# A new order of the same steps on every engine of a six-block megakernel

## The chip, the cores and the metric

The kernel runs on one core of a Trainium2 chip. It issues to five engines: TensorE (PE, with its weight loads listed as PEld), VectorE (DVE), ScalarE (ACT), GpSimd (POOL) and SyncE (SP), which here issues all DMAs. The metric is the device time of one execution in microseconds (us). Less is better.

## The reference

512 tokens (16 batches of 32) of width 128 pass through six blocks, each a residual `x = x + block(layernorm(x))`:

1. a cross attention with 16 heads, in which each of the 32 queries of a batch sees only its own 16 of 512 context tokens;
2. an RWKV block: three projections of time-shifted tokens, a scan over time, a sigmoid gate, an output projection;
3. a feed-forward part with a shared and eight routed experts, top 2 by `sqrt(softplus(logits))`;
4. a full cross attention, 16 heads, 32 queries over 512 keys in each batch, with a mask and a softmax;
5. a linear attention (`relu + 0.001`) with a GELU feed-forward part, both with layer norms;
6. a mixture of 16 experts, top 1, with a capacity of 32 slots.

## The kernel before, in words

All is float32. Inputs come in a few large DMAs; everything else stays on the core. The work is cut in *streams*. Each engine has one Python generator per stream (`local`, `projections`, `small_stages`, `scores`, `turns`, `outputs`, ...), and each `yield` ends one *step*: some waits on semaphores and then the instructions behind them. The streams are:

- **L**: block 1. 16 pieces of context are projected to keys (L1258), multiplied with queries on DVE (L707), summed over heads (L1247), turned into probabilities, and weighted with the context (L1280, copied by ACT at L504). L1289 ends a half (8 batches) of it.
- **P**: keys and values of block 4, 32 projections (L1219, L1223), copied out by ACT (24) and DVE (8, L748, L750).
- **a** and **b**: blocks 2 and 3 and the queries of block 4, for the first and for the second half of the tokens (`small_stages(0)` and `(1)`): long serial chains of small steps over PE, ACT, DVE and POOL. On DVE, b3 is the residual (L684, after PE's b1), b8 to b11 the time mixes (L779, L784), b12 to b25 the scan, the gate and two reciprocals (L793 to L835).
- **S**, **T**, **V**: block 4. On PE each of 16 S steps computes the scores of a batch in four units (L1390); DVE takes each unit's minimum under the mask (L939) and ACT its exponentials (L567), so DVE and ACT have 64 S steps. T turns a unit around (four transposes on PE, L1404), and ACT (40, L578) or DVE (24, L950) copies it out. V multiplies it with the values (L1420), and DVE picks the heads out (L966, L964).
- **c** and **d**: block 5 and the gate of block 6 for either half; **d** ends with the experts of block 6 and the store. PE's c13 and c14 are the first GELU layer (L1522), c15 the second (L1528, L1535), d4 a transpose of the normalized second half (L1189), d5 three projections of it (L1203, L1462); ACT's c11 is the GELU (L605) and d1 the copy behind d4 (L474).
- **G**: on PE alone, a matmul whose result nobody reads (L1634), a filler.

An engine works through its steps strictly in the order of its row of the table `TURNS`, read by `run`: `S2 b T` stands for two steps of S, one of b, one of T. A step whose semaphore has not come holds all that stands behind it on that engine, also if that could run. The table is written out in the source; nothing on the chip chooses. Below, a letter and a number name a step: DVE's b12 is the twelfth step of b on DVE. A turn of a stream that is used up does nothing.

What each step waits for is in the generators and the same whatever the table says. Those that matter here:

- PE's b1 (L1298) waits for ACT's L22 (L508), the copy behind PE's L43 (L1289).
- PE's S2, S3, S4 wait for all minima of the batch before (`s1_min`, four DVE S steps each).
- PE's T waits for the unit's exponential and for the copy two units earlier; copies from the ninth unit on wait for the V step that frees their buffer (eight buffers, L576, L948).
- DVE's b18 (a scan, L812) waits for ACT's b6 and b7 (L534), these for DVE's b16 and b17; b19 (L816) for POOL's b4 (L427).
- POOL does a11 and a12 (the masked queries, L402; S1 waits for a11), and b3, b4, b5 (L424, L427, L430 and L433: products for DVE's second scan).
- d6 on DVE (L987), then PE's d3 (L1446) and DVE's d7 to d13 lead from V16 to d4.

```
for turn in TURNS[engine].split():
    for _ in range(int(turn[1:] or 1)):
        next(streams[turn[0]], None)
```

Of the kernel before, what the change touches and what calls it, by code (L numbers as in the profile page):

```python
# [11 lines left out]
P = 128  # L12
# [40 lines left out]
def columns(pack):  # L53

    at, out = 0, {}
    for name, n in pack:
# [10 lines left out]

TURNS = {
# [5 lines left out]
    "DVE": (  # L74
# [5 lines left out]
    "ACT": (  # L80
# [3 lines left out]
    "POOL": (  # L84
        "a L2 a4 b a5 b a2 b10 c4 d2 c d3 ")}


class Shifted:
# [1649 lines left out]
```

## Time and profile before

| | us |
|---|---|
| median of the runs (242.47 to 242.64) | 242.55 |
| the profiled execution | 244.06 |
| its span, first to last instruction | 242.30 |

The span is what the views below show. All their times are from its start. A matmul in float32 is two instructions in the trace, a transpose one; their ends are modelled, so PE counts as busy a little beyond what it works. "Idle" of an engine is time in no instruction of it.

### The profile page before, as it was taken

Reading aid. Unit: us, or ns where it says so; the run is one execution under the profiler, and the core shown is the slowest. Engines: PE = TensorE matmul, PEld = TensorE weight load, DVE = VectorE, ACT = ScalarE, POOL = GpSimd, SP = SyncE. Lnnn points to the kernel's source line nnn. Section 1 sums busy time; section 2 is a strip of 40 time slices with the busy share of each in tenths; the row PEclk is TensorE's granted clock in tenths of the full one; section 3 lists DMA queues with packets and bytes.
Section 4 is the critical chain, followed back from the end, with each engine's and each line's share of the span. In section 5 each row is a group of like instructions: output and inputs, shape, how many; then the busy total and the mean of one; then the engine's idle time right before and its main releaser. Section 6 shows DMA issues by size and latency. Waiting matters only on the chain.

```text
span 242.3 us, 5273 instructions
## 1 busy us (share of the span) xinstructions
PE 221.8 (92%) x1992; PEld 155.6 (64%) x1992; DVE 177.3 (73%) x507; ACT 131.9 (54%) x289; POOL 35.3 (15%) x55
## 2 busy tenths in 40 slices
PE   7899999999999997759999998989999979897995
PEld 6332695475887873446665765767667677687495
DVE  2474735999974389998788688998989947824772
ACT  2204661264587046975999977979858361133030
POOL 3020000032231051322040230020000221201000
PEclk9999999999999999998999999999999999999999
DMA  6999959400000000005200420000007999200001
GB/s 190 408 434 447 410 187 222 99 3 0 4 0 0 3 0 1 3 0 127 49 0 4 116 62 3 0 3 1 3 0 262 429 430 397 94 0 0 3 3 43
DMA packets 2905, 26.88 MB, mean 111 GB/s; under 512 B 448, under 2 KB 704, under 8 KB 1344
## 3 DMA queue, kind: packets, MB, share of 16 engines
q1 hardware_dynamic: 2880, 26.54, 30.2%
q8 instruction: 16, 0.26, 0.4%
q14 instruction: 9, 0.07, 0.1%
HBM read 26.28 MB, written 0.26 MB: 110 GB/s over the span
## 4 chain that ended last, share of the span: by engine, by line
PE 58%; DVE 21%; issue 10%; ACT 6%; DMA 3%; POOL 1%; SPq 0%; POOLq 0%; DVEq 0%; ACTq 0%
PE bank L1219 6%; PE bank L1280 6%; DVE ctx_sb L939 6%; PE bank L1258 6%; PE bank L1404 5%; PE bank L1390 5%; PE bank L1223 4%; DMA ctx_sb<-ctx 3%; DVE work_sb L950 2%; ACT ctx_sb L567 2%; PE bank L1247 2%; PE bank L1363 2%; PE bank L1203 2%; PE bank L1625 2%; PE bank L1289 2%
## 5 line engine op out<-in xcount | busy, mean ns | idle before, releaser
L567 ACT ACTIVATE ctx_sb<-ctx_sb,small_sb 128x512 f32<-128x512 f32 x64 | 45.9, 720 | 12.0 <-DVE small_sb L939 11.9
L939 DVE CUSTOM_DVE_ANT_0 ctx_sb<-bank,mask_sb 128x512 f32<-128x512 f32 x64 | 41.7, 685 | 3.3 <-PE bank L1390 3.3
L1404 PE MATMUL bank<-early_sb,ctx_sb 128*128 128x128 f32 x256 | 37.7, 284 | 6.0 <-ACT work_sb L578 3.4
L1404 PEld LDWEIGHTS bank<-early_sb,ctx_sb 128*128 128x128 f32 x256 | 28.4, 143 | 17.6 <-ACT ctx_sb L567 11.5
L376 POOL TENSOR_TENSOR rstd_sb<-veps_sb,minus_half_sb 128x2 f32<-128x2 f32 (+1 forms) x15 | 10.8, 723 | 129.6 <-DVE veps_sb L659 129.6
L578 ACT COPY work_sb<-bank 128x512 f32<-128x512 f32 x40 | 22.2, 575 | 3.9 <-PE bank L1404 3.9
L1390 PE MATMUL bank<-k_sb,work_sb 32*128 32x512 f32 x128 | 18.2, 639 | 3.3 <-DVE small_sb L939 3.0
L707 DVE SCALAR_TENSOR_TENSOR work_sb<-bank,early_sb,work_sb 128x512 f32<-128x512 f32 x16 | 11.9, 747 | 9.4 <-PE bank L1258 8.9
L1420 PEld LDWEIGHTS bank<-work_sb,v_sb 128*32 128x32 f32 x512 | 13.0, 109 | 7.5 <-issue 3.8
L1223 PEld LDWEIGHTS bank<-late_sb,ctx_sb 128*128 128x128 f32 x128 | 15.3, 191 | 3.8 <-issue 3.7
L1420 PE MATMUL bank<-work_sb,v_sb 128*32 128x128 f32 x512 | 17.3, 276 | 0.4 <-DVE work_sb L950 0.4
L1223 PE MATMUL bank<-late_sb,ctx_sb 128*128 128x128 f32 x128 | 16.5, 279 | 1.0 <-DVE v_sb L750 1.0
L950 DVE COPY work_sb<-bank 128x512 f32<-128x512 f32 x24 | 16.4, 682 | 1.0 <-PE bank L1404 1.0
L1219 PE MATMUL bank<-ctx_sb,early_sb 128*128 128x512 f32 x32 | 16.3, 614 | 0.7 <-DMA ctx_sb<-ctx 0.7
L485 ACT ACTIVATE k_sb<-bank,early_sb 128x512 f32<-128x512 f32 x12 | 8.2, 685 | 15.3 <-PE bank L1219 15.2
L1258 PE MATMUL bank<-ctx_sb,early_sb 128*128 128x512 f32 x32 | 15.7, 607 | 0.4 <-DVE work_sb L707 0.2
L487 ACT COPY v_sb<-bank 128x512 f32<-128x512 f32 x12 | 7.0, 584 | 13.8 <-PE bank L1223 13.8
L504 ACT COPY work_sb<-bank 128x512 f32<-128x512 f32 x16 | 9.2, 583 | 7.0 <-PE bank L1280 7.0
L567 ACT ACTIVATION_READ_ACCUMULATOR ctx_sb<-ctx_sb,small_sb 128x1 f32 x64 | 12.3, 192 | 0.0
L316 DVE TENSOR_TENSOR work_sb<-bank,early_sb 128x512 f32<-128x512 f32 x16 | 10.2, 678 | 1.3 <-PE bank L1267 1.3
L474 ACT ACTIVATE lnT_sb<-bank 128x256 f32<-128x256 f32 (+1 forms) x7 | 2.9, 415 | 15.1 <-PE bank L1189 15.1
L1258 PEld LDWEIGHTS bank<-ctx_sb,early_sb 128*128 128x128 f32 x32 | 5.2, 189 | 8.1 <-issue 8.0
(264 smaller groups left out, 400.9 us busy)
## 6 DMA issues: line engine op xcount, KB each, us to landing
k_sb<-moe_w SPq DMA_DIRECT2D x1, 4096.0 KB, 13.6
ctx_sb<-moe_w SPq DMA_DIRECT2D x1, 4096.0 KB, 17.3
ctx_sb<-ctx SPq DMA_DIRECT2D x3, 1024.0 KB, 15.7
late_sb<-late SPq DMA_DIRECT2D x1, 2966.5 KB, 21.8
mask_sb<-ctx_tok SPq DMA_DIRECT2D x1, 2048.0 KB, 14.4
v_sb<-ctx_tok SPq DMA_DIRECT2D x1, 2048.0 KB, 27.8
mask_sb<-mask SPq DMA_DIRECT2D x4, 512.0 KB, 8.0
mask_sb<-mask SPq DMA_DIRECT2D x8, 256.0 KB, 4.5
```

Source lines behind the costliest of these rows:

```text
L567: s.activation(sc[u % NSC], sc[u % NSC], ACT.Exp, bias=smin[:, u:u + 1], scale=-1.0, accum_out=rsum[:, u:u + 1]).then_inc(sig("p1_ready"), 1)
L578: s.copy(pt[j % NPT], bank[TB[j % 2]][:, :]).then_inc(sig("pT_act"), 1)
L707: v.scalar_tensor_tensor(prod[c % HB].rearrange("p (q j) -> p q j", j=LOCAL), bank[c % 2][:, :].rearrange("p (q j) -> p q j", j=LOCAL), wt ...
L939: v.tensor_tensor_reduce(sc[u % NSC], bank[SB[u % GROUPS]][:, :], mask[:, KEYS * b:KEYS * (b + 1)], MASK_BIG, 3e38, ALU.add, ALU.min, smin ...
L950: v.tensor_copy(pt[j % NPT], bank[TB[j % 2]][:, :]).then_inc(sig("pT_dve"), 1)
L1219: last = mm(dst[:, :], wt("wk1"), ctx[:, KEYS * b:KEYS * (b + 1)], start=True, stop=True)
L1223: last = mm(dst[:, P * k:P * (k + 1)], ctx[:, at:at + P], wt("wv1"), start=True, stop=True)
L1258: mm(bank[c % 2][:, :], wt("wk0"), ctx[:, KEYS * c:KEYS * (c + 1)], start=True, stop=True).then_inc(sig("k0_ps"), 1)
L1280: last = mm(bank[c % 2][:, P * k:P * (k + 1)], ctok[h][:, at:at + P], mix[c % NE][:, P * k:P * (k + 1)], start=True, stop=True)
L1390: mm(bank[SB[g]][:, :], qc[b][r, :], k1[r, KEYS * b:KEYS * (b + 1)], start=True, stop=True)\
L1404: last = nc.tensor.transpose(bank[TB[u % 2]][:, P * k:P * (k + 1)], sc[u % NSC][:, P * k:P * (k + 1)], wt("ident"))
L1420: last = mm((bank[OB2][r, 0:P] if b == BATCH - 1 else bank[OB1][r, at:at + P]), vkey[:, b, k, r], pt[(GROUPS * b + g) % NPT][:, P * k:P * ...
```

## The change

Every row of `TURNS` is replaced. Each stream keeps all of its steps and their order; what changes is how the streams interleave on each engine. The new rows also hold one turn more of each stream than it has steps, which does nothing. Of the fillers G, the table before has 30 turns and the new one 25 (the change's own short description speaks of 40; the table and the trace show 30).

The moves that count below, read off the two rows of each engine:

- PE: L13 ahead of P2. L43 and b1 come ahead of a12 to a16 (before: L43 after a13, b1 after a16); b2, b3, b4 come between a14 and P27 (before: b4 after T1). S4 ahead of T10 and T11, b5 between T7 and T8 (before: both T10 and b5 ahead of S4). V5 moves from after b12 to after T24, V9 from after T38 to after T42. At the end c13 stands ahead of V16 and c15 ahead of d4.
- DVE: b3 to b11 stand between a46 and a54 (before: b3 behind a52, b11 behind a57); b12 to b18 ahead of S1, b19 to b22 among S4, P8, S5 and T1, b23 to b25 around S9 (before: b12 behind S4 and the rest spread up to S12). In the tail d15 goes after c29, c30 and c31 ahead of d16, d25 to d27 ahead of c33.
- ACT: b2 to b7 ahead of S1 (before: b2 behind S1, b7 behind S5).
- POOL: b2 ahead of a9, b3 between a11 and a12, d1 ahead of c4.

```diff
@@ -67,22 +67,25 @@
 
 TURNS = {
     "PE": (
-        "L2 P L10 P L P5 L P L8 P L2 a L2 P L3 a L2 a3 L P L P8 L a P L2 P L a L a L a L2 P2 a L P a P a2 L "
-        "a3 b P3 a P a b P2 S b P S T b T4 S V T5 b T S V T2 b T b T S T V b V T b T S T b T b S b V b3 T2 S "
-        "T4 b V T b T3 S V T2 c S T2 V T2 S T2 V T2 c T2 S V T2 c T2 S V T2 c T2 c S V T2 c T c T2 c T S V c "
-        "T2 S c T2 c V T2 V T2 c V c d2 c d G6 d c d4 G3 d G2 d c d c G5 c G d G2 d6 G d G2 d2 G4 d G4 d19 "),
+        "L2 P L11 P5 L P L8 P L2 a L2 P L a L2 a3 P L P L P L2 P5 a P2 L P2 L3 a L a L a L P L2 a L a P b P "
+        "a3 b a2 P b P b P a P a P2 S P2 T S T4 S V T2 b T2 S T2 V T b T b T S T V P b S T2 b V b T b S b T b "
+        "T b2 T2 S T2 V b T2 b V T2 S T2 V T2 S T a V T2 S T2 c T2 c T2 S T V2 T c S T2 c T V T2 c T S V c T2 "
+        "c T2 S T c T2 L c V T2 c S b c T2 V T V T c T2 c V c d3 c d G2 d4 G2 d G d c d c G8 d c d6 G5 d3 V "
+        "G2 d G5 d6 T d11 c d S d2 "),
     "DVE": (
-        "L19 a L a L a L5 a2 L a L a L a L2 a4 L2 a6 L a L a3 L a L a2 L a P L a L a b a b a L2 a L4 a P a9 P "
-        "a4 P a7 b a b a b P b a P b a2 b4 P S4 P b S2 b T b3 S b S b T b2 S b S b S b2 T b S T b4 S2 b S T S "
-        "b6 S2 b T b S b S b2 V b V b V2 T b S2 b S2 b2 S2 b2 S2 b2 T b2 S2 T b S T S b c b c2 T c2 S4 T S2 T "
-        "S2 V4 S T c S3 T c2 T c3 S2 c2 S2 T S4 T c2 T c S2 V S2 c V T V c V c T S4 c2 T S c S2 c S c T c2 d2 "
-        "c T d3 V8 d9 c d c d c d5 c d c d2 c d c d c d c4 d c6 d39 "),
+        "L25 a3 L a4 L2 a L a4 L2 a6 L2 a5 L a L a2 L3 P a2 L2 a2 L3 a L a2 P a3 L b a L a3 P b a6 b3 a2 b2 a "
+        "P a b2 a b a2 b a b P a b3 P a2 b2 P b S4 b2 P b S b T S3 b2 S T b S2 b S b T b2 S T S b S2 b4 T b2 "
+        "S4 b4 S b2 T b a S b S b S P V2 b2 T b2 S V S V S2 b2 T b2 S2 b T S2 b2 T c2 S2 T S2 c T c S4 V T V "
+        "c V S V T c S3 c T c3 S c S2 c S T S c T c2 S3 T c S3 c T V2 S c T V S2 c V T c S c S c T S c3 S c "
+        "S2 c T d3 T V b V3 d V d V3 d4 V d5 c2 d c2 d6 c d6 c3 d c9 d11 c d3 S d8 c d12 L d T d5 "),
     "ACT": (
-        "L2 P3 L P4 a P L8 P L P a4 P a3 P2 L P5 L2 P L a L2 a5 L2 P a3 L P L P a P b P S b2 S2 T b S T S b3 "
-        "T S4 T2 S2 T S T S2 T b S T S b T b2 S b2 S T S b2 S b T2 S7 T S T S2 T b S2 T3 S2 T S2 T S3 T2 S2 T "
-        "S T S2 T S2 T2 S c T S3 T S2 T c4 S2 T2 S2 T2 S3 T S2 T2 S3 T2 c6 d c d c d13 "),
+        "L2 P2 L P3 L a L5 P L3 P2 a2 P a P a4 P5 L P3 L2 a L2 a2 L a2 L P a L2 a2 L a P b P b3 P a b3 P2 S3 "
+        "T S2 T S T S3 T2 S T S3 T S b S T S b2 T b T L S b2 S2 b3 T S4 T2 S2 T S2 T S b S T S3 T2 S T2 b S3 "
+        "T S2 T S T S2 T2 S3 T S2 c T S T S2 T2 S T c4 S3 T S T S2 P T S2 T2 a S3 T2 S4 T c T c5 d c d c d3 c "
+        "d10 T d "),
     "POOL": (
-        "a L2 a4 b a5 b a2 b10 c4 d2 c d3 ")}
+        "L a L a5 b L a2 b a3 b a b7 a b2 c3 d c d c d4 b c ")}
+
 
 
 class Shifted:
```

## Rows read from the trace of the kernel before

**Rows 1.** Shares of the chain that ended last, by engine (the page).

```profile
PE 58%; DVE 21%; issue 10%; ACT 6%; DMA 3%; POOL 1%; SPq 0%; POOLq 0%; DVEq 0%; ACTq 0%
```

**Rows 2.** Busy time in stretches: length, busy per engine (instructions), clock, DMA.

```profile
10.00:82.00 72.00, 71.54 (x428) 44.99 (x427) 48.77 (x107) 32.66 (x61) 9.94 (x15) 1.00 0.46 166
...
92.70:113.40 20.70, 14.63 (x146) 10.09 (x146) 19.62 (x53) 14.60 (x38) 5.13 (x6) 0.92 0.08 20
113.40:188.90 75.50, 71.50 (x844) 49.60 (x840) 65.81 (x201) 64.77 (x157) 9.39 (x10) 1.00 0.18 52
188.90:242.30 53.40, 46.08 (x482) 37.28 (x482) 31.38 (x111) 13.45 (x26) 4.26 (x7) 1.00 0.35 149
```

**Rows 3.** The same view, of two stretches inside the second of these.

```profile
92.70:106.90 14.20, 9.81 (x94) 6.55 (x94) 14.20 (x38) 11.88 (x32) 3.82 (x4) 1.00 0.01 1
...
107.90:111.40 3.50, 2.80 (x16) 2.50 (x16) 2.97 (x9) 0.95 (x3) 0.00 (x0) 0.51 0.00 0
```

**Rows 4.** Two groups of PE instructions by line: busy us, mean ns.

```profile
L1404 PE MATMUL bank<-early_sb,ctx_sb 128*128 128x128 f32 x256 | 37.7, 284 | 6.0 <-ACT work_sb L578 3.4 <-DVE work_sb L950 2.2 <-ACT ctx_sb L567 0.3
...
L1634 PE MATMUL bank<-early_sb 128*128 128x128 f32 x60 | 8.8, 283 | 0.0
```

**Rows 5.** Timeline from 82 to 84, PE and DVE: start us, us.

```profile
82.59 0.61 PE L1203 MATMUL bank<-following_sb,o_sb 128*128 128x128 f32 x4
...
83.65 0.41 DVE L684 TENSOR_TENSOR x_tok_sb<-bank,xb_tok_sb 128x256 f32<-128x256 f32 x1
```

**Rows 6.** Timeline from 92 to 112, DVE and PE: start us, us.

```profile
92.78 0.68 DVE L939 CUSTOM_DVE_ANT_0 ctx_sb<-bank,mask_sb 128x512 f32<-128x512 f32 x1
...
101.42 0.70 DVE L812 TENSOR_TENSOR_SCAN mask_sb<-mask_sb 128x264 f32<-128x264 f32 x1
...
108.69 0.69 DVE L939 CUSTOM_DVE_ANT_0 ctx_sb<-bank,mask_sb 128x512 f32<-128x512 f32 x1
...
111.32 1.14 PE L1390 MATMUL bank<-k_sb,work_sb 32*128 32x512 f32 x8
```

**Rows 7.** Groups of DVE instructions from 92.7 to 109.4: busy us, mean ns.

```profile
L939 DVE CUSTOM_DVE_ANT_0 ctx_sb<-bank,mask_sb 128x512 f32<-128x512 f32 x12 | 7.9, 685 | 0.0
...
L793 DVE TENSOR_TENSOR_SCAN mask_sb<-mask_sb 128x264 f32<-128x264 f32 x1 | 0.7, 693 | 0.0
L797 DVE SCALAR_TENSOR_TENSOR mask_sb<-mask_sb,late_sb 128x256 f32<-128x256 f32 x1 | 0.5, 481 | 0.0
```

**Rows 8.** Timeline around POOL instructions, DVE and POOL: start us, us.

```profile
45.97 1.28 DVE L784 SCALAR_TENSOR_TENSOR mask_sb<-mask_sb,late_sb 128x256 f32<-128x256 f32 x3
...
89.51 2.75 DVE L784 SCALAR_TENSOR_TENSOR mask_sb<-mask_sb,late_sb 128x256 f32<-128x256 f32 x3
...
89.22 2.36 POOL L402 TENSOR_TENSOR work_sb<-work_sb,late_sb 128x256 f32<-128x256 f32 x2 [2.43 <-DVE work_sb L927]
...
100.47 0.42 DVE L808 TENSOR_TENSOR mask_sb<-mask_sb 128x256 f32<-128x256 f32 x1
...
100.47 1.01 POOL L424 TENSOR_TENSOR mask_sb<-mask_sb 128x256 f32<-128x256 f32 x1 [8.89 <-ACT mask_sb L530]
```

**Rows 9.** Timeline from 190 to 202, in order of start.

```profile
190.07 1.08 PE L1420 MATMUL bank<-work_sb,v_sb 128*32 128x128 f32 x32 [0.36 <-DVE work_sb L950]
...
191.08 1.13 PE L1522 MATMUL bank<-lnT_sb,late_sb 128*128 128x256 f32 x4
...
196.52 1.06 ACT L605 ACTIVATE mask_sb<-mask_sb 128x1024 f32<-128x1024 f32 x1
...
197.47 0.59 PE L1189 MATMUL bank<-early_sb,xn_tok_sb 128*128 128x128 f32 x2 [1.35 <-DVE xn_tok_sb L672]
...
198.09 0.56 ACT L474 ACTIVATE lnT_sb<-bank,late_sb 128x256 f32<-128x256 f32 x1 [0.51 <-PE bank L1189]
...
198.34 1.95 PE L1535 MATMUL bank<-late_sb,mask_sb 128*128 128x128 f32 x16
...
200.13 1.06 PE L1203 MATMUL bank<-late_sb,lnT_sb 128*128 128x128 f32 x8
```

## The prediction

> **What bounds the kernel now.** I read the chain that ended last first: PE has 58% of it, DVE 21%, ACT 6% [rows 1]. PE leads, but not alone. For a change that removes no work the question is where PE stands idle, so the next view is busy time by stretch [rows 2]. From 10 to 82 PE is busy 71.54 of 72.00 us: no order of the same steps can gain more than half a microsecond there. From 92.7 to 113.4, where block 4 starts beside the end of b's scan, it is idle 20.70 - 14.63 = 6.1. From 113.4 to 188.9, the long run of S, T and V, it is idle 4.0. The last 53.4 us are one serial chain (block 5 of the second half, then the experts) with 7.3 us idle and fillers besides.
>
> The stretch from 92.7 is the one to look into [rows 3]. From 92.7 to 106.9 DVE is busy 14.20 of 14.20 us while PE does 9.81: DVE is the bound there, and in no other of these stretches is it so full. Behind it, from 107.9 to 111.4, the granted clock is 0.51, the lower of its two levels (1.2 GHz), after PE had been idle 4.4 of 14.2 us. What PE did in those 3.5 us takes about half at the full level, so the fall costs up to 1.7.
>
> **The sum.** It is made as a difference against the profiled span of 242.30; what lies around it (244.06 for that execution) is not touched. The difference is then taken from the median of the runs, 242.55. No step is added or removed but five filler turns, 8.8 / 30 = 0.29 us of PE each [rows 4]. Before and after they stand in waits of the tail, five or fewer together where PE waits for DVE; value 0, bounds -0.3 (one of them in the way before) and +1.5 (the waits shorter than the five that now stand together).
>
> *10 to 82.* L13 ahead of P2 gives block 1's first softmax a step of about 1 us, but P2 is then owed later, and with PE full the stretch ends when its work is done. Value 0, bounds -0.5 and +1 (+ is slower).
>
> *82 to 113.4, b ahead of S1.* PE's b1 starts at 82.59, behind a12 to a16, P24 and P25; DVE's b3 waits for it and starts at 83.65 [rows 5]. In the new order b1 passes these, some 6 to 7 us of PE work, so I place b3 near 77, where DVE has little to do (48.77 busy in the 72 us up to 82). What matters is the stretch behind S1. DVE begins S1 at 92.78 and ends S12 at 109.38 [rows 6], 16.6 us almost without a gap: twelve S of 0.685 that overlap a little, a few copies, and fourteen steps of b [rows 7]. Seven of these, b12 to b18, now stand ahead of S1: two scans of 0.70, three fused operations of 0.48 and two plain ones of 0.42 [rows 6 to 8], 3.7 us; b26 (0.42) comes in. So S1 to S12 takes 16.6 - 3.7 + 0.4 = 13.3 us. Does S1 keep its start? DVE has 3.7 us more ahead of it, but b3 to b9 (about 2.8) are done while it idled, and the three time mixes need not 2.75 us but the 1.28 of the first half [rows 8], 1.5 less: S1 is not later for want of DVE. So S12 ends near 106.1.
>
> PE's S4 needs S12. Before, T10, b5 and T11 stood between, at the low clock, and S4 began at 111.32 [rows 6]. Now b5 is earlier and T10 and T11 are behind S4, so S4 begins near 106.3: 5.0 earlier, less 1.2 for the two T (37.7 / 64 = 0.59 each [rows 4]) still owed. Of the 3.8 I take 3.5, since b18 and b19 now wait on ACT and POOL at close quarters. Bounds: 0, and 6.1 + 1.7 = 7.8 gained, if all of PE's idle time and the low clock went.
>
> *113.4 to 188.9.* PE's b8 to b15 run ahead of the T beside them, so that b's waits fall in time that S and T fill. At most the 4.0 us of idle time can go [rows 2]. Against it, V5 and V9 stand later: ACT's T26 and DVE's T16 need V9, which gives their buffer free, and ACT may sit there for S12, T42 and V9, 1.14 + 0.59 + 1.08 = 2.8 us [rows 4, 6, 9]. Bounds 4.0 gained and 2.8 lost. ACT has 10.7 us idle in the stretch, and takes most of that hold out of these; I take 1.7 gained, a little under half of the idle time.
>
> *188.9 to the end.* Before, d4 ran at 197.47, its copy d1 was done at 198.65, and d5 began only at 200.13, since c15 (from d4's end at 198.06 to 200.29, 2.2 us) stood between: 1.5 us lost [rows 9]. Now c15 goes first. It needs the GELU, which ended at 197.58, 6.5 after c13's start. c13 now leads V16 by one step of about 1.0 instead of following it by as much, so counted from V16's start the GELU ends at +5.5, c15 at +7.7, d4 at +8.3, d1 at +8.9, and d5 starts near +9.0 against 200.13 - 190.07 = +10.06: 1.0 gained. d15, c30 and c31 ahead of d16 and d25 to d27 ahead of c33 are a few tenths against each other. Bounds: 1.5 gained, all that d5 lost; and 1.5 lost, if the GELU is as late as before against V16 (+7.5): then d5 starts at +11.0 and c13 has held V16 for half a microsecond. I take 1.0, by c13's place.
>
> Sum: 0 + 3.5 + 1.7 + 1.0 = 6.2 us. 242.55 - 6.2 = **236.4 us**, 2.5% less. A measurement of this kernel can tell about 2%, that is 4.85 us, from no change: the bounds are 237.7 and 247.4.
>
> **The rivals.**
>
> *The lead is given back.* DVE (65.81 of 75.50) and ACT (64.77) are nearly as full as PE (71.50) in the run of S, T and V [rows 2]; a lead won by 113.4 is kept only if that loop doesn't stall elsewhere, and V9 is such a place. If the stretch keeps its 75.5 us, the one before gives 2.5 and the tail 0.8, the time is 239.3. For it: three engines within 7 us of each other. Against: the new order there is close to the old one.
>
> *b holds S1 (the slower side).* DVE's S1 now stands behind b18, which goes through ACT twice; S1 had no such wait. From b3 (83.65) to the end of b18 (102.1) the old order took 18.5 us [rows 5, 6]. If b1 can't come earlier, because PE's L43 waits for the last copies of block 1 among the expert steps on ACT, S1 begins near 102.1 instead of 92.8, and all of the 9.3 falls on what follows: 236.4 + 9.3 = 245.7. It decides once S1 begins later than 92.8 + 6.2 = 99.0. Against it: b1 would have to lose all that the moves give it.
>
> *POOL's port.* POOL's a11, b3, a12, b4 and b5 now come one after another while DVE does b16 to b21. Under L402 three time mixes took 2.75 us instead of 1.28, a collision of 1.5; but L808, begun with L424, took 0.42 [rows 8]. Two such collisions on a full DVE cost 3.0: 239.4. The Trainium skill (SBUF — State Buffer, Who interferes with whom) says that a VectorE instruction with two SBUF inputs and a GpSimd instruction that reads SBUF exclude each other, and that the later of the two waits out the whole of the earlier. The 2.75 agrees; the 0.42 fits only if L808 came first. By that rule each of b16 to b21 is exposed.
>
> *The clock falls again.* With fewer fillers and c15 held for the GELU, or around T2 to S3, PE may be idle enough for another 3.5 us at the lower level: 1.7 lost, 238.1. For it: the fall at 107.9 came after idle time [rows 3]. Against: the 1.35 us ahead of d4 [rows 9] brought none. The Trainium skill (TensorE: Matmul & The Clock Gate, What's actually happening) has it that the slow level is the default and activity lifts it; this case's one fall agrees.
>
> **How the numbers follow.** Forecast 0.52 (own range 233.5 to 238.5), lead given back 0.24, port 0.09, clock 0.08, b holds S1 0.07. The range is 233.4 to 241.2. Its low end, 9.1 gained, is 5.0 + 2.6 + 1.5: the second stretch without what T10 and T11 owe, two thirds of the idle time of the third, all of d5's loss. Its high end lies 1.8 above the three rivals at 238.1, 239.3 and 239.4, for two of them together. Left out are the slower rival and the tails of the bounds, about 0.15. Faster by over 2% needs 237.7: most of the forecast and a part of the clock's case, 0.56. Slower by over 2%: b holding S1 by more than 11 us, 0.05. Within: 0.39.
>
> **What would show it.** In the new profile DVE's b18 should end before its S1, S1 begin at 92 to 94, the run from S1 to S12 take about 13.3 us, and PE's S4 begin near 106. The low clock in the middle should be gone. PE's last T should come 4 to 7 us before 188.9. In the tail c15 should stand ahead of d4, and d5 start within 9.5 us of V16. The main step is wrong if S1 begins after 96, the third if the last T is less than 3.5 us earlier, and the tail's if d4 waits for c15 by more than 1 us.

## The result and the profile after

The new order takes 236.6 us (median of 11 runs, 234.8 to 237.6) against 242.9 (10 runs, 242.3 to 248.9): the ratio is 0.972, with a 95% interval of 0.968 to 0.976. The forecast was 236.4. The profiled execution took 236.25 with a span of 234.50, 7.80 less than the 242.30 of before.

Lines are numbered 3 higher than before (L942 is the old L939). The chain that ended last, from the page, has the engines of [rows 1], with more PE and less DVE:

```profile
PE 62%; DVE 14%; issue 12%; ACT 7%; POOL 2%; DMA 1%; POOLq 0%; DVEq 0%; ACTq 0%
```

Busy time by stretch of the changed kernel. The second stretch now runs from DVE's S1 to PE's T12, the third from there to the end of T64, the same events that bound the stretches of [rows 2]:

```profile
10.00:82.00 72.00, 71.35 (x426) 45.99 (x425) 51.46 (x116) 31.91 (x60) 10.06 (x16) 0.98 0.45 163
92.00:108.20 16.20, 13.64 (x152) 9.45 (x152) 16.17 (x48) 13.58 (x34) 5.01 (x6) 1.00 0.19 45
108.20:183.10 74.90, 73.80 (x847) 52.67 (x844) 64.90 (x203) 64.94 (x157) 8.59 (x8) 0.95 0.16 49
183.10:234.50 51.40, 44.74 (x470) 35.65 (x469) 31.43 (x108) 12.78 (x25) 4.84 (x7) 1.00 0.37 155
```

The first number is the length, the next PE's busy time. Set against [rows 2]:

- *Up to S1.* It begins on DVE at 92.00, 0.78 earlier [rows 6]. PE is still full from 10 to 82.
- *S1 to T12.* 16.2 us in place of 20.7. PE's idle time fell from 6.1 to 2.6, its busy time by 1.0: the low clock behind 107.9 [rows 3] is gone. DVE is busy 16.17 of 16.20, so it is still the bound.
- *T12 to T64.* Only 0.6 shorter, 74.9 for 75.5. Two things hide in it: PE's idle time fell from 4.0 to 1.1, but its busy time, for the same work, rose from 71.5 to 73.8, and the clock column says why (0.95 for 1.00).
- *T64 to the end.* 51.4 for 53.4, 2.0 less.

The sum is 0.7 + 4.5 + 0.6 + 2.0 = 7.8. Timeline rows of DVE and PE of the changed kernel, which answer to [rows 5, 6]:

```profile
75.01 0.42 DVE L687 TENSOR_TENSOR x_tok_sb<-bank,xb_tok_sb 128x256 f32<-128x256 f32 x1 [0.95 <-PE bank L1206]
...
89.62 0.48 DVE L808 SCALAR_TENSOR_TENSOR mask_sb<-mask_sb,small_sb 128x256 f32<-128x256 f32 x1
90.13 0.73 DVE L811 TENSOR_TENSOR mask_sb<-mask_sb 128x256 f32<-128x256 f32 x1
...
91.38 0.69 DVE L815 TENSOR_TENSOR_SCAN mask_sb<-mask_sb 128x264 f32<-128x264 f32 x1
92.00 0.66 DVE L942 CUSTOM_DVE_ANT_0 ctx_sb<-bank,mask_sb 128x512 f32<-128x512 f32 x1
...
104.38 0.68 DVE L942 CUSTOM_DVE_ANT_0 ctx_sb<-bank,mask_sb 128x512 f32<-128x512 f32 x1
...
105.12 1.14 PE L1393 MATMUL bank<-k_sb,work_sb 32*128 32x512 f32 x8 [0.38 <-DVE small_sb L942]
```

b3 (L687) begins at 75.01, the scan b18 (L815) ends against S1 (the first L942), S12 (104.38) ends 13.1 us after S1 began, and S4 on PE follows at 105.12.

The clock is the other half. Two stretches of the changed kernel, clock in the third column from the right:

```profile
79.30:82.70 3.40, 3.40 (x19) 3.40 (x18) 2.05 (x5) 0.38 (x1) 0.00 (x0) 0.50 0.00 0
123.60:130.50 6.90, 6.90 (x29) 5.85 (x28) 3.31 (x11) 4.02 (x11) 0.00 (x0) 0.51 0.01 4
```

That is three times 3.4 us at 1.2 GHz where the profiled execution of before had one, and PE was busy throughout.

The tail, which answers to [rows 9]:

```profile
182.93 1.04 PE L1525 MATMUL bank<-lnT_sb,late_sb 128*128 128x256 f32 x4
183.97 1.08 PE L1423 MATMUL bank<-work_sb,v_sb 128*32 128x128 f32 x32
188.30 1.06 ACT L608 ACTIVATE mask_sb<-mask_sb 128x1024 f32<-128x1024 f32 x1
189.41 2.05 PE L1538 MATMUL bank<-late_sb,mask_sb 128*128 128x128 f32 x16 [1.00 <-ACT mask_sb L608]
191.29 0.38 PE L1192 MATMUL bank<-early_sb,xn_tok_sb 128*128 128x128 f32 x2
191.71 0.56 ACT L477 ACTIVATE lnT_sb<-bank,late_sb 128x256 f32<-128x256 f32 x1 [2.36 <-PE bank L1192]
192.33 1.16 PE L1206 MATMUL bank<-late_sb,lnT_sb 128*128 128x128 f32 x8 [0.21 <-ACT lnT_sb L477]
```

c13 (182.93) is ahead of V16 (183.97), the GELU ends at 189.36, c15 stands ahead of d4, and d5 (192.33) comes 8.36 us behind V16, where it came 10.06 behind.

Executions of one kernel differ in how many stretches they spend at the lower clock; each run's record has its mean clock, and one stretch of 3.4 us takes 0.007 off it. Times are therefore also compared at the same mean clock (us, number of runs in brackets; runs at a lower mean clock than 0.979 are left out):

| | 1.000 | 0.993 | 0.986 | 0.979 |
|---|---|---|---|---|
| old order | 242.3-242.8 (19) | 243.6-244.0 (2) | 244.3-245.7 (11) | 245.2-247.7 (4) |
| new order | | 234.8 (1) | 235.4-236.0 (3) | 236.3-237.2 (7) |
| new to T14, then old | 238.5 (1) | 239.2-239.4 (2) | 241.4 (1) | 241.5-243.0 (5) |
| new to b11, then old | 240.8 (2) | 242.6-242.7 (2) | 243.5-243.7 (2) | 244.0-244.1 (2) |
| old to 112 us, then new | | 237.0-238.8 (3) | 240.0 (1) | 241.0 (1) |
| old to 170 us, then new | | 241.4-241.8 (2) | 242.5-243.0 (3) | |
| old to T64, then new | 241.9-242.3 (3) | 243.5 (1) | 243.5-245.3 (3) | |
| new, c15 behind d4 | | | 237.5-238.3 (2) | 238.8-239.4 (2) |
| new, V5 and V9 early | | 236.3 (1) | 237.9 (1) | 238.3-238.4 (2) |

### The profile page after: what moved, and what is told of

Same layout as the page of the kernel before. It is cut to its first block, busy times and chain, and to the rows that moved or that the text cites. A ratio compares the mean times of both kernels' runs of the same rounds, so it can differ in the third digit from the quotient of the medians.

```text
span 234.5 us, 5254 instructions
## 1 busy us (share of the span) xinstructions
PE 221.4 (94%) x1982; PEld 157.3 (67%) x1982; DVE 176.1 (75%) x507; ACT 131.7 (56%) x289; POOL 34.2 (15%) x55
## 4 chain that ended last, share of the span: by engine, by line
PE 62%; DVE 14%; issue 12%; ACT 7%; POOL 2%; DMA 1%; POOLq 0%; DVEq 0%; ACTq 0%
PE bank L1407 10%; PE bank L1283 6%; PE bank L1222 6%; PE bank L1393 6%; PE bank L1261 4%; PE bank L1423 4%; DVE ctx_sb L942 3%; PE bank L1206 2%; ACT ctx_sb L570 2%; PE bank L1628 2%; PE bank L1292 2%; PE bank L1618 2%; PE bank L1602 2%; PE bank L1192 1%; PE bank L1366 1%
## 5 line engine op out<-in xcount | busy, mean ns | idle before, releaser
L570 ACT ACTIVATE ctx_sb<-ctx_sb,small_sb 128x512 f32<-128x512 f32 x64 | 45.8, 720 | 2.5 <-DVE small_sb L942 2.4
L942 DVE CUSTOM_DVE_ANT_0 ctx_sb<-bank,mask_sb 128x512 f32<-128x512 f32 x64 | 41.7, 682 | 4.8 <-PE bank L1407 3.2
L581 ACT COPY work_sb<-bank 128x512 f32<-128x512 f32 x40 | 22.8, 577 | 8.5 <-PE bank L1407 6.5
L1226 PEld LDWEIGHTS bank<-late_sb,ctx_sb 128*128 128x128 f32 x128 | 15.9, 192 | 3.4 <-issue 3.1
L507 ACT COPY work_sb<-bank 128x512 f32<-128x512 f32 x16 | 9.3, 584 | 7.2 <-PE bank L1283 7.0
L570 ACT ACTIVATION_READ_ACCUMULATOR ctx_sb<-ctx_sb,small_sb 128x1 f32 x64 | 12.3, 192 | 0.0
```

The costliest lines, as they stand in the source:

```text
L570: s.activation(sc[u % NSC], sc[u % NSC], ACT.Exp, bias=smin[:, u:u + 1], scale=-1.0, accum_out=rsum[:, u:u + 1]).then_inc(sig("p1_ready"), 1)
L581: s.copy(pt[j % NPT], bank[TB[j % 2]][:, :]).then_inc(sig("pT_act"), 1)
L942: v.tensor_tensor_reduce(sc[u % NSC], bank[SB[u % GROUPS]][:, :], mask[:, KEYS * b:KEYS * (b + 1)], MASK_BIG, 3e38, ALU.add, ALU.min, smin ...
L1226: last = mm(dst[:, P * k:P * (k + 1)], ctx[:, at:at + P], wt("wv1"), start=True, stop=True)
```

## The experiments

Kernels of two orders are made in this way: all that one order begins before a point of its own trace, then the rest in the other's order.

```python
early = first[engine][:n]      # up to its last step that began before the point
order = early + [s for s in second[engine] if s not in early]
```

**The lead alone** (new up to T14 on PE, then old).

> The new order up to T14 on PE (what it begins in its first 111 us), then the old order to the end. If the gain is made ahead of T15 and the rest of the new order only keeps it, the time is 242.9 less 5 to 6, about 237.4, and PE's T15 begins near 112.7. If the new order of the long run of S, T and V is what keeps that lead (the old one would give it back, as in the first rival), less than 3.5 us remain: over 239.4. The clock should fall once before b1's stage ends, near 79, as in the changed kernel, and not near 123, since the old order has steps of S and T between the eight-row steps b11 to b13.

Measured: 0.988 (0.982 to 0.994), median 241.7, because most executions fell two or three times in the clock; 238.5 at full clock (one execution), 4.1 below the old order. That lies between the two cases of the expectation. T15 began at 112.30 and no fall came near 123; one came at 79. So the lead is worth 4.1 at full clock (4.2 to 4.8 at 0.993). The old middle neither gives it back nor adds to it: from T15 to the end of T64 this kernel takes 71.8 us,

```profile
112.30:184.10 71.80, 68.21 (x820) 47.48 (x820) 62.76 (x190) 61.03 (x147) 9.33 (x9) 1.00 0.15 46
```

and the old order 71.9 (116.95 to 188.89).

**Which half of the lead** (new up to DVE's b11, then old).

> The new order for what it begins in its first 85 us (b1 to b11 early, on every engine), the old one behind that, so b12 to b18 stand among the scores again, on ACT and POOL too. If b12 to b18 ahead of S1 are what shortens the run from S1 to S12, that run takes 16.6 us again, S1 is up to 1 us earlier, and 0.5 to 1.5 us remain of the lead: 241.1 to 242.1 at full clock. If the early b1 alone makes the lead, the time is that of the kernel with the new order up to T14: 238.5 at full clock.

Measured: 0.997 (0.991 to 1.002); 240.8 at full clock. Of the 4.1 at full clock the new order of the first 85 us, with b1 to b11 early, makes 1.8 (S1 begins 2.1 us earlier than in the old order, more than the 1 us expected), and what follows it up to T14, with b12 to b18 ahead of S1, the other 2.3. Its timeline on DVE, S1, b18 (L815) and S12:

```profile
90.64 0.69 DVE L942 CUSTOM_DVE_ANT_0 ctx_sb<-bank,mask_sb 128x512 f32<-128x512 f32 x1 [1.25 <-PE bank L1393]
...
99.29 0.70 DVE L815 TENSOR_TENSOR_SCAN mask_sb<-mask_sb 128x264 f32<-128x264 f32 x1
...
106.56 0.68 DVE L942 CUSTOM_DVE_ANT_0 ctx_sb<-bank,mask_sb 128x512 f32<-128x512 f32 x1
```

From 90.64 to 107.24 is 16.6 us again, as in the old order, against 13.1 with b18 ahead.

**The scan behind the scores, a first attempt.**

```diff
-DVE   a b a b P a b3 P a2 b2 P b S4 b2 P b S
+DVE   a b a P a P a2 P S4 b9 P b S
-ACT   P b P b3 P a b3 P2 S3 T S2 T S
+ACT   P b P b3 P a b P2 S3 T S b2 S T S
-POOL  a b a b7
+POOL  a2 b8
```

> The new order with the scan of b put back behind the first scores: DVE's b12 to b18 behind S4, ACT's b6 and b7 behind its S4, POOL's b3 behind a12; b1 to b11 stay early. If it is b12 to b18 ahead of S1 that shortens the run from S1 to S12, this run takes 3.7 us longer than its 13.1 us and S4 on PE begins 2.5 to 4 us later against b1, as S1 itself comes 1 us earlier: 239 to 240. If only the early b1 counts, the time is that of the changed kernel, 236.6.

Measured: 1.015 (1.006 to 1.024), 247.3, far outside both. The move left ACT's b5 (L533) ahead of ACT's first scores, and it needs b15, now behind S4 on DVE:

```profile
94.96 0.63 ACT L533 ACTIVATE mask_sb<-mask_sb 128x512 f32<-128x512 f32 x1 [8.27 <-DVE mask_sb L805]
...
98.78 0.72 ACT L570 ACTIVATE ctx_sb<-ctx_sb,small_sb 128x512 f32<-128x512 f32 x1
```

ACT's S1 (L570) waited until 98.78, PE's S4 until 115.64. It shows what one step out of place costs on an engine that works in order, and nothing of the question; the run above answers that.

**The middle and the tail without the lead** (old up to 112.4 us, then new).

> The old order for all that it begins in its first 112.4 us (up to S4 and V2), the new one behind that. At a clock of 0.993: if the new order of the long run gains by itself (b8 to b15 in time that S and T fill, V5 and V9 later), it adds 2.1 to 3.2 us to the 2.4 of the last 70 us: 238.5 to 239.5. If its gain needs b to be ahead already, only the 2.4 remain: 241.6.

Measured: 0.977 (0.969 to 0.986); 237.0, 237.1 and 238.8 at a clock of 0.993. The new middle gains by itself, and more than was expected: with the last 70 us 4.8 to 7.0 against the old order at that clock. The lead's 4.2 to 4.8 and these make 9 to 11.8, where the new order has 8.8 to 9.2: between nothing and about 3 us are won by either, and are not won twice. Three executions that differ by 1.8 at one mean clock don't say how much it is.

**The last 70 us, and the tail alone** (old up to 170 us, and up to T64, then new).

> The old order for all that it begins in its first 170 us, the new one behind that. Against the kernel that took the new order only behind T64, c9 to c12 and DVE's c15 to c27 now also follow the new order. If c13 held V16 there because c12 came late, V16 now begins within 1.5 us of T64 and d5 within 8.5 us of V16: 1.6 to 2.1 us faster than before at the same clock, 240.6 to 241.0 at full clock. If the tail's gain needs more of the new middle, under 0.6 us: over 242.

> The old order up to T64 on PE, then the new one (c13 ahead of V16, c15 ahead of d4, 25 fillers). If the tail's gain is c15's place, the time is 242.9 less 1.6 to 2.0, about 241.1, and d5 begins within 8.6 us of V16. If the 2 us seen in the changed kernel come from what the streams had done before T64, less than 0.6 remain: over 242.3.

Measured: the first 0.994 (0.988 to 1.000), about 2.2 below the old order at the same clock; the second 1.000 (0.995 to 1.005), 0.5 below at full clock, the second case of its expectation. From the tail alone, c12 (L1192), its copy, c13 and V16, and d5:

```profile
187.65 0.59 PE L1192 MATMUL bank<-early_sb,xn_tok_sb 128*128 128x128 f32 x2 [0.22 <-DVE xn_tok_sb L668]
188.27 0.56 ACT L477 ACTIVATE lnT_sb<-bank,late_sb 128x256 f32<-128x256 f32 x1 [0.66 <-PE bank L1192]
188.89 1.13 PE L1525 MATMUL bank<-lnT_sb,late_sb 128*128 128x256 f32 x4 [0.66 <-ACT lnT_sb L477]
189.95 1.08 PE L1423 MATMUL bank<-work_sb,v_sb 128*32 128x128 f32 x32
...
198.37 0.82 PE L1206 MATMUL bank<-late_sb,lnT_sb 128*128 128x128 f32 x5 [0.21 <-ACT lnT_sb L477]
```

c15's place does what it should, d5 is 8.42 behind V16. But c12 came behind T64, so c13 waited for its copy and held V16, which began 3.1 us after T64 began instead of 1.8. With c9 to c12 in the new order as well:

```profile
186.69 0.38 PE L1192 MATMUL bank<-early_sb,xn_tok_sb 128*128 128x128 f32 x2
...
188.09 1.04 PE L1525 MATMUL bank<-lnT_sb,late_sb 128*128 128x256 f32 x4
...
189.13 1.08 PE L1423 MATMUL bank<-work_sb,v_sb 128*32 128x128 f32 x32
...
197.50 1.16 PE L1206 MATMUL bank<-late_sb,lnT_sb 128*128 128x128 f32 x8 [0.21 <-ACT lnT_sb L477]
```

V16 comes 1.5 behind the start of T64 (187.66) and d5 8.37 behind V16. The tail's gain is c15's place, and c12 ahead of T63 is its condition.

**c15 back behind d4.**

```diff
-c V c d3 c d G2 d4
+c V c d4 c G2 d4
```

> The new order with one move on PE: c15 behind d4, as in the old order. If c15's place is the tail's gain, d5 comes 1.0 to 1.6 us later against V16 and the time is 237.6 to 238.2. If d4 is late for another reason (DVE's norm), d4 begins no earlier than 7.3 us behind V16 and c15 then costs its whole 2.05: 238.7. If c15 costs nothing there, 236.6.

Measured: 0.983 (0.980 to 0.987), 2.1 to 2.4 more than the new order at the same clock. d4 began 7.07 behind V16, hardly earlier than the 7.32 with c15 ahead of it: DVE's norm is what d4 waits for, so c15, 2.05 us long in the new order, fills that wait there and comes on top of it here. Here PE was idle for 3.1 us ahead of d4, and the clock fell:

```profile
189.63 0.59 PE L1192 MATMUL bank<-early_sb,xn_tok_sb 128*128 128x128 f32 x2 [3.08 <-DVE xn_tok_sb L675]
...
190.53 3.55 PE L1538 MATMUL bank<-late_sb,mask_sb 128*128 128x128 f32 x16
```

c15 took 3.55 in place of 2.05.

**V5 and V9 near their old places.**

```diff
-b T b2 T2 S T2 V b
+b T b2 V T2 S T2 b
-T2 c T2 c T2 S T V2 T
+T2 c T V T c T2 S T V T
```

> The new order with V5 behind b15 and V9 behind T38 on PE, near their old places. If their later place holds ACT and DVE copies (the loss bounded at 2.8 us in the sum), this is faster by 0.5 to 1.5 us: 235.1 to 236.1. If the later place is what lets S8 and T21 to T24 go ahead, it is slower by 0.5 to 1.1, one step of V: 237.1 to 237.7. Read at the same mean granted clock as the changed kernel.

Measured: 0.975 (0.967 to 0.984); 1.5 to 2 us slower than the new order at the same clock. Two kernels with one stretch at the low clock in the middle, T12 to T64: first V early, then the new places (of the run with c15 moved):

```profile
107.50:183.10 75.60, 73.36 (x847) 51.67 (x844) 65.31 (x203) 65.27 (x157) 8.60 (x8) 0.98 0.16 48
```

```profile
108.00:181.70 73.70, 72.34 (x847) 51.52 (x844) 64.90 (x203) 64.88 (x157) 8.60 (x8) 0.98 0.17 49
```

1.9 us, of which 0.9 are idle time of PE (2.24 and 1.36); the other 1.0 stands in its busy time and is not explained. A step of V is 1.08 us of PE that hands DVE and ACT little, while S and T keep them fed: that is the reason I would give, argued from the order. Later places for V were a gain, not the loss that the forecast allowed for.

**No fillers.**

```diff
-d G2 d4 G2 d G d c d c G8 d c d6 G5 d3 G2 d G5
+d7 c d c d c d10
```

> The new order without any of the 25 fillers. If they stand in PE's waits and do nothing for the clock, the time is that of the changed kernel less 0 to 0.4 us: 236.2 to 236.6, and the clock in the tail stays at 1.0. If they hold the clock, one to three stretches of 3.4 us at the lower level appear behind 190 us, each worth about 1.2 us: 237.8 to 240.

Measured: 0.986 (0.977 to 0.996), 240.7, 4.1 more than the new order; the mean clock of its four runs was 0.936 to 0.957. In its tail:

```profile
199.30:209.60 10.30, 7.82 (x28) 6.63 (x29) 4.98 (x21) 2.06 (x6) 1.39 (x2) 0.52 0.23 96
216.30:222.90 6.60, 4.82 (x15) 4.04 (x15) 4.36 (x21) 0.79 (x2) 0.00 (x0) 0.50 0.00 0
```

Five stretches at the lower clock where the new order has none, and where one to three were expected. The fillers are there for the clock, and 25 were enough in the profile of the new order.

**Against the falls at 79 and 123: two attempts, and one for DVE.** In the first, P24 goes between a13 and a14 and V4 behind b11. In the second a12 goes ahead of b1. The third adds to the second that ACT copies P28 in place of DVE.

```diff
-P b P a3 b a2 P ... V b T b S b T b
+P b a2 P a b a2 P ... b T b V S b T b
-a P b P a3 b a2 P
+a P a b P a2 b a2 P
```

> The new order with two steps moved on PE: P24 between a13 and a14, and V4 between b11 and S7, so that matmuls with 128 rows stand between those with 8. If the eight-row steps one after another are what lets the granted clock fall at 79.3 and at 123.6, most of the 10 us at the lower level goes and the time falls by 1 to 3 us, to 233.6 to 235.6. If the falls come from idle time of PE (4.2 us between 92 and 106), they stay and the time is that of the changed kernel, 236.6.

> The new order with one move on PE: a12 ahead of b1 (P23, a12, b1, P24, a13 in place of P23, b1, P24, a12, a13), so that fewer eight-row matmuls stand together. If they let the clock fall at 79, one stretch less falls in most executions: mean clock up by 0.007 and 0.9 to 1.4 us less than the changed kernel, 235.2 to 235.7. b1 comes 1 us later, and its norm has that much time before b2. If the fall has another cause, no change: 236.6; if b1's delay reaches b18 and S1, 237.6.

> As the run before, and ACT in place of DVE copies P28, behind its b5, so that DVE's b16 no longer waits behind that copy of 0.7 us. If DVE is the bound from b12 to S12, b18 ends 0.6 us earlier and so do S1 to S12 on DVE: 0.5 to 0.7 us less than the run before. If ACT's b6 and b7 come later for the copy, or PE's chain to S1 is what S1 waits for, no gain: 0 to 0.2.

Measured: the first 0.977 (0.975 to 0.979), about 1.6 us slower than the new order at the same clock, with a16 ending a microsecond later (82.83 against 81.84) and the falls at 79 and 123 both there. Its expectation speaks of 4.2 us of idle time of PE between 92 and 106 in the new order; it is 2.6 (11.44 busy of 14.00). The second 0.969 (0.963 to 0.975) and the third 0.966 (0.961 to 0.972): medians of 235.6 and 235.1, with intervals that overlap that of the new order, and at the same clock the same time (234.6 to 235.2, and 234.3 to 235.1, at 0.993). The profile of the second has the fall at 79.9, that of the third does not. b18 came no earlier for the copy moved: in the third it began 19.4 us after L43, and 19.1 in the two other profiles of the new lead without a fall at 79 (c15 moved, V moved). Of their twelve executions six spent only one stretch at the lower clock, of the new order's twelve only one, so the place of a12 may bear on how often the clock falls at 79; one of the two profiles has that fall all the same. No version here is shown to be faster than the new order.

## Why the forecast came out as it did

The time (236.6 for 236.4) is right, and the lead's mechanism is. But two terms were too small, and a rival that was given 0.08 took part in it. At one mean clock (0.993) the new order is 8.8 to 9.2 us faster, not 6.2; but seven of its twelve executions spend three stretches at the lower clock, where 19 of 49 of the old order's spend none, and that takes back about as much as the terms lacked. That the sum came out within 0.2 us is luck.

*82 to 113.4: 3.5 forecast, 5.2 measured.* Each mark came: b18 ended against S1, S1 at 92.00 (92 to 94), 13.1 us to S12 (13.3), S4 at 105.12 (near 106). The 1.7 that were missing are the low clock's 1.0, which stood in the bounds and not in the value, and S1's own 0.8: "S1 is not later for want of DVE" was too careful, it came earlier. The cut at b11 shows both parts of the reason: 1.8 up to there, with S1 earlier, and 2.3 behind it, with b12 to b18 ahead of S1. The rival that b holds S1 had its point at 99.0; b18 and S1 met at 92.

*113.4 to 188.9: 1.7 forecast, 0.6 measured.* The step that failed is twofold. The idle time that goes was taken at a little under half of 4.0; 2.9 went. And V5 and V9 were priced as a risk of up to 2.8, where V early costs 1.9, 0.9 of it idle time; the share of the early b8 to b15 in the 2.9 was not separated. Against that stand 2.3 us of PE's busy time at the low clock, which the sum did not hold. With one low stretch in place of two this middle takes 73.7 us (the run with c15 moved) in place of 74.9, so one without any would take near 72.5, an estimate from these two: 3.0 less than the old one. "PE's last T 4 to 7 us before 188.9" came true (183.09, 5.8 earlier), but only as a sum of a larger lead and a middle that gave almost nothing net.

*The tail: 1.0 forecast, 2.0 measured.* c15's place gave 1.7 (d5 at 8.36 behind V16, forecast 9.0, bound 8.6 by all that d5 lost), and V16 came 0.3 closer to T64. The GELU ended 5.4 behind V16, as forecast (5.5). The sum had d4 begin at 7.7, at the end of c15, and take 0.6; it began at 7.32 and took 0.38. The condition of this gain, c12 ahead of T63, was not in the forecast; without it the loss named there, c13 holding V16, is real and eats most of the gain (0.5 left).

*The fillers: 0 forecast.* Nothing contradicts it for five of 30: the tail of the profile had no fall, and from d5 to the end both orders take 42.17 us. That all of them together are worth 4 us was not seen.

*The lead is given back: 239.3, 0.24.* It was not in the new order, whose middle is 0.6 shorter. With the old middle the lead was kept too.

*POOL's port: 239.4, 0.09.* Of b16 to b21, one paid: L811 took 0.73 us, 0.3 more than L808 of before [rows 8]; POOL's L405 had begun 0.35 earlier. L815 took 0.69, as the 0.70 of [rows 6], begun at 91.38, just ahead of a POOL step. The POOL rows:

```profile
89.78 0.79 POOL L405 TENSOR_TENSOR work_sb<-work_sb,late_sb 128x256 f32<-128x256 f32 x1 [3.47 <-DVE work_sb L930]
...
91.41 1.95 POOL L405 TENSOR_TENSOR work_sb<-work_sb,late_sb 128x768 f32<-128x768 f32 x1
```

The Trainium skill (SBUF — State Buffer, Who interferes with whom) has it that the one that issues first keeps the port and the other waits. Both pairs of rows agree: L815, begun first, lost nothing, and L811, begun second, was late, though by 0.1 less than a wait to the end of L405 (90.57) would make it. By the rule each of b16 to b21 was exposed; five of the six began at moments when it cost nothing.

*The clock falls again: 238.1, 0.08.* This came about, with three stretches in place of one in the profiled pair. The rival looked for them where PE is idle (T2 to S3, ahead of d4); in the new order neither place fell, and at d4 it fell only where c15 had been taken out of the wait ahead of it.

The difference of the two medians (6.3) is less than that of the two profiled spans (7.8), since the profiled execution of before had one stretch at the low clock and took 1.1 more than its median, and that of after 0.4 less than its own.

## What to carry to other kernels

A reordering is worth what the engines that are full in a stretch get done before it begins: here DVE, whose 3.7 us of scan went from the full 16.6 us into time ahead of it. A step that others need only later belongs into a wait (c15, by the run that moved it; for V this is argued), and a step that goes ahead of the path (c13) needs its own inputs as much earlier (c12). A table that PE follows must be read for the clock as well as for waits, and versions compared at the same mean clock.

## What was not expected of the hardware

The clock fell while PE had no idle time. The stretch ahead of the first fall, and what PE did in it last:

```profile
71.40:79.30 7.90, 7.90 (x62) 4.90 (x62) 3.36 (x13) 4.54 (x7) 1.15 (x2) 1.00 0.01 2
```

```profile
74.75 1.02 PE L1222 MATMUL bank<-ctx_sb,early_sb 128*128 128x512 f32 x2
75.71 1.99 PE L1349 MATMUL bank<-work_sb,late_sb 8*128 8x256 f32 x8
77.68 0.71 PE L1357 MATMUL bank<-late_sb,work_sb 8*128 8x128 f32 x4
78.32 0.71 PE L1360 MATMUL bank<-late_sb,work_sb 64*128 64x128 f32 x4
```

Behind 75.71 PE does a12 to a14, matmuls over 8 partitions, then over 64. Ahead of the fall at 123.6 come b11 and b12, again over 8, with S7 (32 partitions each) between:

```profile
120.58 0.91 PE L1349 MATMUL bank<-mask_sb,late_sb 8*128 8x256 f32 x3
...
121.55 1.02 PE L1393 MATMUL bank<-k_sb,work_sb 32*128 32x512 f32 x5
122.73 1.21 PE L1349 MATMUL bank<-mask_sb,late_sb 8*128 8x256 f32 x4 [0.17 <-DVE mask_sb L913]
```

The Trainium skill (TensorE: Matmul & The Clock Gate, What's actually happening) ties the clock to how busy PE has lately been. With "busy" read as this profile's busy time, the fall at 79.3 does not fit, and the measurement decides. That the matmuls over few partitions are what lets the clock fall is not shown.

In the middle, all nine profiles with the new order around b11 to b13 have the fall there (between 123 and 143), all five with the old order around them have none; the old one has V5, over 128 partitions, between b12 and b13. A full step just there was not tried: V4 behind b11 and V5 behind b15 did not help. The fall at 79 is there in five profiles with the new order of a12 to a16 or nearly that, and missing in five: which executions have it stays open. Nor does the number of falls settle the time: one kernel took 237.0 and 238.8 us at the same mean clock. Whether the place of the fall makes that difference is not shown.
